# Two rings of PSUM banks in attention: small uses moved to other slots and to the single banks, and a slot's units issued apart

## The chip, the core and the metric

One core of a Trainium2 chip runs the kernel. Its engines are TensorE (PE, matrix products into PSUM), VectorE (DVE), ScalarE (ACT), GpSimd (POOL) and SyncE (SP, which issues most DMA). Each works through its own list of instructions in the order in which the code issues them, and waits for the others at semaphores. The metric is the device time of one execution in microseconds (us).

## What is computed

Eight sequences of 512 tokens with 128 features go through differential attention and then through a layer with eight experts, each followed by a residual sum and a layer norm. The parts that matter here are the attention and the way to the choice of an expert:

```python
s = jnp.einsum('bthd,bshd->bhts', q, k) * scale          # 32 score maps, head dimension 4
s = jnp.where(mask[None, None], s, jnp.finfo(s.dtype).min)
p = jax.nn.softmax(s, axis=-1)
...
attn = attn1 - lambda_full * attn2
rms = jnp.sqrt(jnp.mean(attn * attn, axis=-1, keepdims=True) + EPS)
attn = attn / rms * rms_w
...
x = _layernorm(x + attn @ Wo)
logits = x @ router_w + router_b                         # one of 8 experts for each token
max_ind = jnp.argmax(route, axis=1)
y = jax.nn.silu(a) * g @ w2[e]
```

## The kernel before

**Phases and slots.** The attention runs in 34 phases g. Each of the first 32 phases takes two of a sequence's eight key heads, so four phases make a batch (one sequence). A phase has nine slots t. In a slot PE makes two things. The first is the scores of phase g in natural order (`nat_mask` lays the causal mask into a bank, `nat_part` adds the products), two units of 512 columns into one double bank of PSUM, a pair. VectorE takes the row maxima of a pair in one instruction (L1329, 128 x 1024). The second is the scores of phase g - 2 transposed (`st_mask`, `st_part`), with the maxima already subtracted through three more rows, two units into two single banks. ScalarE takes each of them through one exponential (L911). A unit is made of masks on 32 rows and products on 24 or 27 rows, in halves of 64 columns, so the natural units of a slot lie on one half of PE's row groups and the transposed ones on the other. In the same slots PE multiplies the probabilities of phase g - 2 or g - 3 by v (L715, called a pass below). Pass 0 stands in slot 3, pass 1 in slot 5, 2 in 6, 3 in 7, 4 in 8, 5 in slot 0 of the next phase, 6 and 7 together in its slot 1. Slots 2 and 4 have none. When pass 7 is done, ScalarE copies the sums out (`ot`, L965) ahead of the exponentials of slot 2.

**Small uses.** All other products of PE are small uses that borrow a bank in some slot: `turn_max` (slot 2) and `turn_ot` (slot 4) in each phase; q, q2, k, k2 and v of a later batch; and in a chain for each finished batch `turn_attn`, `wo`, `turn_x1`, `router`, `rank`. The tables PAIR_USES, BATCH_USES, CHAIN and CHAIN_SHORT (the last but one batch) hold phase lag and slot. PE does a use behind the scores of its slot and ahead of its passes. `wo`, `router` and `rank` are emptied by VectorE (FOR_DVE), the others by ScalarE. JOBS tells after which unit VectorE does the small vector work of the chain.

**Rings.** The two pairs form one ring, three single banks another. Whatever is written next in a ring waits until the entry that many places back has been emptied (`nat_wait`, `st_wait`). A use for VectorE takes a whole pair, a use for ScalarE a single bank. So scores that follow a use wait for a later emptying than they otherwise would: without a use the second transposed unit waits for the first exponential of the slot before, behind one use it waits for the second.

**Order in a slot.** `scores` issues masks and products of both kinds alternately, natural and transposed, first all masks of the four units, then the products. PE starts its work in order, so natural products stand behind a mask that waits for a single bank.

**Beside it.** POOL rotates the next batch's x (`turn`), splits q and k, normalises, and in `sort` scatters a batch's rows into their experts' regions with four indirect DMAs (L1164, slot 6 of the phase with lag 12). After the phases comes the expert stage, which the change doesn't touch but for a wait at its start.

Of the kernel before, what the change touches and what calls it, by code (L numbers as in the profile page):

```python
# [50 lines left out]
NC = len(CH)  # L51
# [50 lines left out]
def outs_before(j, par):  # L102
# [13 lines left out]
BATCH_USES = [(6, "q", -4), (8, "q2", -4), (2, "k", -3), (6, "k2", -3), (2, "v", -2)]  # L116
# [4 lines left out]
CHAIN = {"turn_attn": (8, 8), "wo": (9, 8), "norm": (10, 3), "turn_x1": (10, 8), "router": (11, 2),  # L121
         "chances": (11, 6), "rank": (12, 2), "sort": (12, 6)}
CHAIN_SHORT = {"turn_attn": (8, 2), "wo": (8, 4), "norm": (8, 5), "turn_x1": (9, 1), "router": (9, 3),
# [10 lines left out]
JOBS_SHORT = {"stats": (8, 9), "choose": (9, 7), "chance": (9, 12), "place": (9, 13)}  # L134
# [43 lines left out]
def rings():  # L178

    nat, st, nat_out, st_out = {}, {}, 0, 0  # L180
    nat_at, st_at = [], []
    for g in range(PHASES):
        for t in range(NC):
            if g < NS:
                nat["max", g, t] = len(nat_at)
                nat_out += 1
                nat_at.append(nat_out)
            if 0 <= g - LAG < NS:
                for u in (2 * t, 2 * t + 1):
                    st["exp", g - LAG, u] = len(st_at)  # L190
                    st_out += 1
                    st_at.append(st_out)
            for name, n in uses(g, t):
                if name in FOR_DVE:
                    nat[name, n] = len(nat_at)
                    nat_out += 1
                    nat_at.append(nat_out)
                else:
                    st[name, n] = len(st_at)
                    st_out += 4 if name == "v" else 1  # L200
                    st_at.append(st_out)
    return nat, st, nat_at, st_at


NAT_NO, ST_NO, NAT_OUT, ST_OUT = rings()
# [3 lines left out]
def build(nc, xT, x, wq, wv, wo, lam, rms, router_w, router_b, w12, c_rope, c_sign, c_ident, c_mask, c_tri, c_iota,  # L209
          c_rows, c_pad, out):  # L210
    with ExitStack() as ctx:
# [185 lines left out]
        s_sfree = sem("s_sfree")  # L397
        s_pv = sem("s_pv")
# [52 lines left out]
        def st_wait(eng, no):  # L451

            if no >= ST_RING:
                eng.wait_ge(s_sfree, ST_OUT[no - ST_RING])

        def place(name, n):
# [3 lines left out]
            if name in FOR_DVE:  # L460
                return nat_b[NAT_NO[name, n] % NAT_RING][:, 0:512], s_nat, NAT_NO[name, n], s_nfree
            return st_b[ST_NO[name, n] % ST_RING], s_st, ST_NO[name, n], s_sfree

        def emptied(eng, name, n):
# [3 lines left out]
            elif name in FOR_DVE:  # L468
                eng.wait_ge(s_nfree, NAT_OUT[NAT_NO[name, n]])
# [149 lines left out]
        def _(pe):  # L619
# [52 lines left out]
            def scores(g, t):  # L672
# [8 lines left out]
                for u in (2 * t, 2 * t + 1):  # L681
                    if has_nat:
                        if u % 2 == 0:
                            nat_wait(pe, NAT_NO["max", g, t])
                        nat_mask(g, u)
                    if has_st:
                        st_wait(pe, ST_NO["exp", g - LAG, u])
                        st_mask(g - LAG, u)
                order = [0] if i == 0 else [1] if i == NB else [0, 1] if 2 * i > NB else [1, 0]
                for second in order:  # L690
                    for u in (2 * t, 2 * t + 1):
                        if has_nat:
                            m = nat_part(g, u, second)
                            if u % 2 and second == order[-1]:
                                m.then_inc(s_nat, 1)
                        if has_st:
                            m = st_part(g - LAG, u, second)
                            if second == order[-1]:
                                m.then_inc(s_st, 1)
# [36 lines left out]
            def use(name, n):  # L736
# [3 lines left out]
                elif name in FOR_DVE:  # L740
                    nat_wait(pe, no)
# [77 lines left out]
            def turn_x(j):  # L819
                k, n = j // RING, j % RING  # L820

                if j == 0:
                    wait(pe, s_sfree, ST_OUT[-1])
                wait(pe, s_xs[n], 16 * (k + 1))
# [907 lines left out]
```

## Time and profile before

| | us |
|---|---|
| median of 3 runs (684.01 to 688.81) | 688.17 |
| the profiled execution, its own time | 683.32 |
| its span, first to last instruction | 681.5 |
| PE busy with products | 569.8 |
| VectorE busy | 501.4 |
| ScalarE busy | 427.9 |
| first and last row maximum start at | 30.8 and 505.6 |

Times below count from the start of the span. PE's products overlap, so its busy time isn't its peak. The granted clock is the share of PE's full clock that it was given. "Idle before" is the time an engine stood still ahead of an instruction, with the instruction that ended it.

### The profile page before, as it was taken

Reading aid. Unit: us, or ns where it says so; the run is one execution under the profiler, and the core shown is the slowest. Engines: PE = TensorE matmul, PEld = TensorE weight load, DVE = VectorE, ACT = ScalarE, POOL = GpSimd, SP = SyncE. Lnnn points to the kernel's source line nnn. Section 1 sums busy time; section 2 is a strip of 40 time slices with the busy share of each in tenths; the row PEclk is TensorE's granted clock in tenths of the full one; section 3 lists DMA queues with packets and bytes.
Section 4 is the critical chain, followed back from the end, with each engine's and each line's share of the span. In section 5 each row is a group of like instructions: output and inputs, shape, how many; then the busy total and the mean of one; then the engine's idle time right before and its main releaser. Section 6 shows DMA issues by size and latency. Waiting matters only on the chain.

```text
span 681.5 us, 29422 instructions
## 1 busy us (share of the span) xinstructions
PE 569.8 (84%) x12409; PEld 314.9 (46%) x12409; DVE 501.4 (74%) x997; ACT 427.9 (63%) x896; POOL 311.7 (46%) x509
## 2 busy tenths in 40 slices
PE   3188999899988997998899879979997798699983
PEld 1034344344433443443344334433443487599983
DVE  2287988988985895699589858977973488756663
ACT  1105888887876885787588758867876525234432
POOL 3222052463564565266526643531544205735574
PEclk9655999999998998899899889978989899899997
DMA  3514212322411331151123113311105553635580
GB/s 121 164 48 126 70 48 80 90 53 76 109 31 47 105 85 36 44 137 53 44 76 108 29 43 78 93 36 37 45 6 179 160 168 129 193 133 187 186 272 24
DMA packets 44484, 63.85 MB, mean 94 GB/s; under 512 B 13440, under 2 KB 35584, under 8 KB 44080
## 3 DMA queue, kind: packets, MB, share of 16 engines
q1 hardware_dynamic: 38816, 54.38, 27.3%
q0 software_dynamic: 2272, 4.69, 1.9%
q10 hardware_dynamic: 3264, 2.89, 1.3%
q8 instruction: 98, 1.61, 1.0%
q14 instruction: 34, 0.28, 0.1%
HBM read 43.88 MB, written 21.65 MB: 96 GB/s over the span
## 4 chain that ended last, share of the span: by engine, by line
PE 50%; DVE 22%; issue 10%; ACT 8%; POOL 3%; DMA 2%; another core or an unknown queue 2%; ACTq 0%; SPq 0%; POOLq 0%; DVEq 0%
PE bank L715 15%; DVE mr L1329 14%; PE pair L840 7%; ACT work L911 7%; PE pair L629 4%; PE pair L647 4%; PE bank L666 4%; PE bank L629 3%; PE bank L853 3%; PE bank L723 2%; PE bank L726 2%; PE bank L733 1%; PE pair L762 1%; POOL out_dram L1206 1%
## 5 line engine op out<-in xcount | busy, mean ns | idle before, releaser
L1329 DVE TENSOR_REDUCE mr<-pair 128x16 f32<-128x1024 f32 x288 | 345.2, 1217 | 92.6 <-PE pair L647 66.6
L911 ACT ACTIVATE work<-bank 128x512 f32<-128x512 f32 x576 | 313.3, 597 | 100.1 <-PE bank L666 70.8
L715 PE MATMUL bank<-work,v_aug 128*32 128x512 f32 (+7 forms) x2048 | 180.9, 431 | 3.3 <-issue 3.3
L666 PE MATMUL bank<-qd,kd 27*64 27x64 bf16 (+7 forms) x2048 | 131.7, 296 | 1.7 <-issue 1.6
L647 PE MATMUL pair<-kd,qd 24*64 24x512 bf16 (+7 forms) x2048 | 129.6, 307 | 0.2 <-issue 0.2
L629 PE MATMUL bank<-bits 32*64 32x64 bf16 (+2 forms) x2304 | 106.6, 214 | 24.5 <-ACT work L911 15.1
L629 PEld LDWEIGHTS pair<-bits 32*64 32x64 bf16 x2304 | 53.6, 108 | 157.8 <-issue 83.7
L629 PE MATMUL pair<-bits 32*64 32x64 bf16 (+2 forms) x2304 | 93.2, 217 | 30.6 <-DVE mr L1329 16.4
L840 PE MATMUL pair<-xr,wbuf 128*128 128x256 f32 (+1 forms) x368 | 76.5, 363 | 5.9 <-DVE xr L1584 4.4
L1088 POOL CAST msplit<-mt 128x32 bf16<-128x32 f32 x32 | 6.8, 212 | 161.5 <-DVE mt L1339 161.5
L629 PEld LDWEIGHTS bank<-bits 32*64 32x64 bf16 x2304 | 58.7, 105 | 45.4 <-ACT work L911 32.4
L715 PEld LDWEIGHTS bank<-work,v_aug 128*32 128x32 f32 x2048 | 46.8, 110 | 56.0 <-issue 32.5
L840 PEld LDWEIGHTS pair<-xr,wbuf 128*128 128x128 f32 x368 | 63.4, 199 | 14.2 <-DVE xr L1584 5.7
L1022 ACT ACTIVATE sa<-pair 128x256 f32<-128x256 f32 (+1 forms) x92 | 30.7, 350 | 52.5 <-PE pair L840 44.1
L666 PEld LDWEIGHTS bank<-qd,kd 27*64 27x64 bf16 x2048 | 52.5, 110 | 2.2 <-issue 2.1
L1164 POOL DMA_INDIRECT x_sorted<-x_all,pos_u x32 | 31.8, 993 | 43.9 <-DVE pos_u L1419 36.4
L647 PEld LDWEIGHTS pair<-kd,qd 24*64 24x64 bf16 x2048 | 48.3, 112 | 1.1 <-issue 1.1
L1621 DVE TENSOR_TENSOR u_s<-sa,pair 128x256 f32<-128x256 f32 (+1 forms) x92 | 32.6, 376 | 19.3 <-ACT sa L1022 18.5
L1206 POOL DMA_INDIRECT out_dram<-ynorm,row_u x39 | 39.6, 1014 | 9.1 <-issue 8.7
L1060 POOL TENSOR_TENSOR xr<-xt_s,rope 128x512 f32<-128x512 f32 x28 | 34.7, 1271 | 16.8 <-DMA xt_s<-in_xT 16.8
L853 PE MATMUL bank<-wbuf,u_s 128*128 128x128 f32 x312 | 38.6, 275 | 0.0
L1216 POOL TENSOR_TENSOR rstd<-var,half 128x2 f32<-128x2 f32 (+1 forms) x23 | 15.5, 673 | 48.8 <-DVE var L1610 48.6
(204 smaller groups left out, 682.8 us busy)
## 6 DMA issues: line engine op xcount, KB each, us to landing
wbuf<-in_w SPq DMA_DIRECT2D x23, 768.0 KB
qk_parts<-parts SPq DMA_DIRECT2D x90, 128.0 KB, 2.4
kd<-qk_parts SPq DMA_DIRECT2D x64, 96.0 KB
qd<-qk_parts SPq DMA_DIRECT2D x64, 96.0 KB
x_sorted<-in_c_pad SPq DMA_DIRECT2D x9, 390.0 KB, 4.4
xr<-x_sorted SPq DMA_DIRECT2D x16, 130.0 KB
xt_s<-in_xT SPq DMA_DIRECT2D x8, 256.0 KB, 3.8
xn<-in_x SPq DMA_DIRECT2D x7, 256.0 KB, 4.2
```

Of the source, the lines that this page charges most:

```text
L629: pe.matmul(bk[L * c:L * c + L, :].rearrange("p (n t) -> p n t", t=L)[:, first:first + step * (wide - 1) + 1:step, cols], unit_h[lo:lo + L ...
L647: m = pe.matmul(bk[L * c:L * c + L, cols], qd[lo:lo + KROWS, s % 2, second, c, L * n:L * n + L], kd[lo:lo + KROWS, s % 2, second, c, 0:key ...
L666: m = pe.matmul(bk[L * c:L * c + L, cols], kd[lo:lo + KROWS + MAXROWS, s % 2, second, c, L * n:L * n + L], qd[lo:lo + KROWS + MAXROWS, s % ...
L715: m = pe.matmul(pv_b[32 * t:32 * t + 32, L * kb:T], v_aug[:, vb, kv + v, kb, :], cols, start=kb == 0, stop=True, skip_group_check=True)
L840: m = pe.matmul(banks[f][:, h * SLOT:h * SLOT + P * WIDE[j]], wbuf[:, n, h * FFN + f * P:h * FFN + (f + 1) * P], xst[:, n % 2, 0:P * WIDE[j]],
L853: m = pe.matmul(banks[5 + n % 2][:, a * P:(a + 1) * P], u_s[:, n % 2, f, a * P:(a + 1) * P], wbuf[:, n, 2 * FFN + f * P:2 * FFN + (f + 1) ...
L911: nc.scalar.activation(prob[:, pos, r, :], st_b[no % ST_RING][:, :], ACT.Exp, scale=HD ** -0.5).then_inc(s_sfree, 1)
L1060: nc.gpsimd.tensor_tensor(xr[:, i, :], xt_s[:, :], rope[:, i, :], ALU.mult).then_inc(s_xr, 1)
L1164: nc.gpsimd.indirect_dma_start(out=x_sorted, out_offset=bass.IndirectOffsetOnAxis(pos_u[:, n:n + 1], 0), in_=x1_all[:, n, :], in_offset=None)\
L1206: nc.gpsimd.indirect_dma_start(out=out, out_offset=bass.IndirectOffsetOnAxis(row_u[:, j, a:a + 1], 0), in_=ynorm[:, j % 2, a, :], in_offse ...
L1329: V.tensor_reduce(mr[:, s % 2, :, i, i:i + NB], nat_b[no % NAT_RING].rearrange("p (r n t) -> p r n t", r=2, t=L), AX.X, ALU.max)\
L1621: V.tensor_tensor(u_s[:, j % 2, f, 0:cols], sa[:, f, 0:cols], banks[f][:, SLOT:SLOT + cols], ALU.mult)\
```

## The change

The change has three parts. First, `wo`, `router` and `rank` no longer take a pair: they take a single bank of the ring of three, which VectorE empties and counts on a semaphore of its own (`s_dfree`). The pair ring then holds scores alone. Second, some uses move, so that but for one slot no slot holds two: k from slot 2 to 1, v from 2 to 5, turn_attn from 8 to 5, router and rank from 2 to 3, and in the short chain turn_attn from 2 to 1 and wo from 4 to 3. Third, in a slot behind one with a use (in phases 2 to 31), `scores` issues masks and products of the two natural units first and those of the transposed units after them.

```diff
-BATCH_USES = [(6, "q", -4), (8, "q2", -4), (2, "k", -3), (6, "k2", -3), (2, "v", -2)]
+BATCH_USES = [(6, "q", -4), (8, "q2", -4), (1, "k", -3), (6, "k2", -3), (5, "v", -2)]
...
+                st[name, n] = len(st_at)
                 if name in FOR_DVE:
-                    nat[name, n] = len(nat_at)
-                    nat_out += 1
-                    nat_at.append(nat_out)
+                    dve_at[len(st_at)] = len(dve_at) + 1
...
-            if no >= ST_RING:
+            if no - ST_RING in DVE_OUT:
+                eng.wait_ge(s_dfree, DVE_OUT[no - ST_RING])
+            elif no >= ST_RING:
                 eng.wait_ge(s_sfree, ST_OUT[no - ST_RING])
...
-                for second in order:
+                apart = has_nat and has_st and uses(*((g, t - 1) if t else (g - 1, NC - 1)))
+                for nat, st in ((True, False), (False, True)) if apart else ((has_nat, has_st),):
                     for u in (2 * t, 2 * t + 1):
...
+                        if nat:
+                            if u % 2 == 0:
+                                nat_wait(pe, NAT_NO["max", g, t])
+                            nat_mask(g, u)
+                        if st:
+                            st_wait(pe, ST_NO["exp", g - LAG, u])
+                            st_mask(g - LAG, u)
+                    for second in order:
+                        for u in (2 * t, 2 * t + 1):
+                            if nat:
+                                m = nat_part(g, u, second)
...
+                            if st:
+                                m = st_part(g - LAG, u, second)
```

On PE, before, from the end of slot 2 of phase 19 into slot 3 (L746 is turn_max, L771 the router, L629 masks, L647 natural and L666 transposed products; pair0 and pair1 are the pairs, bank4 to bank6 the single banks):

```order
L746 MATMUL bank6<-bits,msplit 96x128
L771 MATMUL pair1<-rw_s,x1t 128x8 x4
L629 MATMUL pair0<-bits 64x2x64 x2
L629 MATMUL pair0<-bits 64x2x32 x2
L629 MATMUL bank4<-bits 64x128 x2
L629 MATMUL bank4<-bits 64x2x32 x2
L629 MATMUL pair0<-bits 64x2x64 x2
L629 MATMUL pair0<-bits 64x2x32 x2
L629 MATMUL bank5<-bits 64x128 x2
L629 MATMUL bank5<-bits 64x2x32 x2
L647 MATMUL pair0<-kd,qd 64x64 x2
L666 MATMUL bank4<-qd,kd 64x64 x2
```

Now, slot 3 of the same phase from its natural products on (every line number is one lower, L716 is the pass):

```order
L646 MATMUL pair0<-kd,qd 64x64 x4
L646 MATMUL pair0<-kd,qd 64x448 x4
L628 MATMUL bank5<-bits 64x128 x2
L628 MATMUL bank5<-bits 64x2x32 x2
L628 MATMUL bank6<-bits 64x128 x2
L628 MATMUL bank6<-bits 64x2x32 x2
L665 MATMUL bank5<-qd,kd 64x64 x2
L665 MATMUL bank6<-qd,kd 64x64 x2
L665 MATMUL bank5<-qd,kd 64x448 x2
L665 MATMUL bank6<-qd,kd 64x448 x2
L770 MATMUL bank4<-rw_s,x1t 128x8 x4
L716 MATMUL bank7<-work,v_aug 32x512 x4
```

All natural work stands ahead of the first transposed mask, and the router has moved from slot 2 and a pair to slot 3 and a single bank, ahead of pass 0.

On PE, before, the end of slot 1 of phase 17 (L715 is passes 6 and 7):

```order
L647 MATMUL pair0<-kd,qd 64x512 x2
L666 MATMUL bank6<-qd,kd 64x512 x2
L647 MATMUL pair0<-kd,qd 64x512 x2
L666 MATMUL bank4<-qd,kd 64x512 x2
L715 MATMUL bank7<-work,v_aug 32x192 x4
L715 MATMUL bank7<-work,v_aug 32x256 x4
L629 MATMUL pair1<-bits 64x128 x2
```

Now, the same place (L724 and L727 are k):

```order
L665 MATMUL bank6<-qd,kd 64x512 x2
L646 MATMUL pair0<-kd,qd 64x512 x2
L665 MATMUL bank4<-qd,kd 64x512 x2
L724 MATMUL bank5<-xr,wq_s 32x256 x4
L727 MATMUL bank5<-xr,wq_s 32x256 x4
L716 MATMUL bank7<-work,v_aug 32x192 x4
L716 MATMUL bank7<-work,v_aug 32x256 x4
```

k's eight products stand between the scores of slot 1 and its double pass; before, they stood behind turn_max in slot 2.

On PE, before, the end of slot 8 of phase 16 (L723 and L726 are q2, L756 is turn_attn):

```order
L647 MATMUL pair0<-kd,qd 64x256 x2
L666 MATMUL bank4<-qd,kd 64x256 x2
L723 MATMUL bank5<-xr,wq_s 32x256 x4
L726 MATMUL bank5<-xr,wq_s 32x256 x4
L756 MATMUL bank6<-ident,dn 128x128 x4
L715 MATMUL bank7<-work,v_aug 32x128 x4
L629 MATMUL pair1<-bits 64x64 x2
```

Now, the end of slot 5 of that phase (L755 is turn_attn):

```order
L665 MATMUL bank5<-qd,kd 64x384 x2
L665 MATMUL bank6<-qd,kd 64x384 x2
L755 MATMUL bank4<-ident,dn 128x128 x4
L716 MATMUL bank7<-work,v_aug 32x448 x4
L628 MATMUL pair0<-bits 64x2x64 x2
```

turn_attn has left the slot of q2 and stands in slot 5, ahead of pass 1.

## Rows read from the trace of the kernel before

**Rows 1.** The page: PE's busy time, and the costliest group of VectorE (busy, mean, idle)
```profile
PE 569.8 (84%) x12409; PEld 314.9 (46%) x12409; DVE 501.4 (74%) x997; ACT 427.9 (63%) x896; POOL 311.7 (46%) x509
L1329 DVE TENSOR_REDUCE mr<-pair 128x16 f32<-128x1024 f32 x288 | 345.2, 1217 | 92.6 <-PE pair L647 66.6
```

**Rows 2.** Timeline of ScalarE, phase 17, slot 4 (start, duration, what, idle before)
```profile
283.47 1.08 ACT L911 ACTIVATE work<-bank 128x512 f32<-128x512 f32 x2 [0.37 <-PE bank L666]
```

**Rows 3.** Timeline of PE, phase 17, pass 0 and slots 4 to 6
```profile
281.93 1.07 PE L715 MATMUL bank<-work,v_aug 128*32 128x512 f32 x8
282.92 0.24 PE L629 MATMUL pair<-bits 32*64 32x128 bf16 x2
...
283.38 0.66 PE L752 MATMUL bank<-ident,ot 128*128 128x128 f32 x4
...
284.61 0.24 PE L629 MATMUL bank<-bits 32*64 32x128 bf16 x2 [0.20 <-ACT work L911]
...
285.03 0.96 PE L715 MATMUL bank<-work,v_aug 128*32 128x448 f32 x8
285.92 0.24 PE L629 MATMUL pair<-bits 32*64 32x128 bf16 x2
```

**Rows 4.** Timeline of VectorE, phase 17, slots 3, 5 and 6
```profile
282.06 1.23 DVE L1329 TENSOR_REDUCE mr<-pair 128x16 f32<-128x1024 f32 x1 [1.09 <-PE pair L647]
...
285.13 1.22 DVE L1329 TENSOR_REDUCE mr<-pair 128x16 f32<-128x1024 f32 x1 [0.39 <-PE pair L647]
286.51 1.23 DVE L1329 TENSOR_REDUCE mr<-pair 128x16 f32<-128x1024 f32 x1 [0.16 <-PE pair L647]
```

**Rows 5.** Timeline of PE, phase 32, slot 5: transposed units alone, then pass 1
```profile
513.31 0.28 PE L629 MATMUL bank<-bits 32*64 32x128 bf16 x8
...
513.74 0.58 PE L715 MATMUL bank<-work,v_aug 128*32 128x448 f32 x4
```

**Rows 6.** Timelines of PE and ScalarE, phase 17: double pass, copy ot, k's products
```profile
278.25 0.96 PE L715 MATMUL bank<-work,v_aug 128*32 128x192 f32 x16
...
280.46 0.64 PE L723 MATMUL bank<-xr,wq_s 128*32 128x256 f32 x8 [0.59 <-ACT work L911]
...
281.46 0.24 PE L629 MATMUL pair<-bits 32*64 32x128 bf16 x2
...
279.31 0.60 ACT L965 ACTIVATE ot<-bank 128x512 f32<-128x512 f32 x1
```

**Rows 7.** Timelines of ScalarE and VectorE, phase 18: v's copies, maximum of slot 4
```profile
295.77 1.65 ACT L918 ACTIVATE v_aug<-bank 64x256 f32<-64x256 f32 x4 [0.56 <-PE bank L733]
...
298.62 1.23 DVE L1329 TENSOR_REDUCE mr<-pair 128x16 f32<-128x1024 f32 x1 [1.04 <-PE pair L647]
```

**Rows 8.** Timelines of phase 19: router, exponentials of slot 2, maximum of slot 4
```profile
308.65 1.06 PE L771 MATMUL pair<-rw_s,x1t 128*128 128x8 f32 x8 [0.21 <-DVE mr L1329]
...
308.19 1.10 ACT L911 ACTIVATE work<-bank 128x512 f32<-128x512 f32 x2
...
311.84 1.22 DVE L1329 TENSOR_REDUCE mr<-pair 128x16 f32<-128x1024 f32 x1
```

**Rows 9.** Timeline of VectorE, phase 12: maximum of slot 3, behind rank
```profile
197.79 1.22 DVE L1329 TENSOR_REDUCE mr<-pair 128x16 f32<-128x1024 f32 x1 [0.56 <-PE pair L647]
```

**Rows 10.** Timelines after the scatters of phase 16: turn_attn, first maximum of phase 17
```profile
274.35 1.12 PE L756 MATMUL bank<-ident,dn 128*128 128x128 f32 x4
...
276.89 1.22 DVE L1329 TENSOR_REDUCE mr<-pair 128x16 f32<-128x1024 f32 x1 [2.64 <-PE pair L647]
```

**Rows 11.** Stretches: length, busy of PE, PEld, DVE, ACT, POOL, granted clock, DMA
```profile
66.00:209.40 143.40, 128.13 (x3755) 59.06 (x3753) 123.71 (x155) 118.39 (x239) 64.75 (x110) 1.00 0.26 71
260.60:264.00 3.40, 3.40 (x76) 1.69 (x76) 2.55 (x5) 2.41 (x6) 0.83 (x1) 0.50 0.04 9
...
451.70:465.40 13.70, 11.88 (x204) 4.97 (x200) 7.09 (x10) 6.46 (x13) 3.99 (x4) 0.50 0.08 25
```

**Rows 12.** Timeline of PE, phase 33: turn_x1 waits for POOL
```profile
520.37 0.63 PE L767 MATMUL bank<-ident,x_all 128*128 128x128 f32 x4 [0.59 <-POOL x_all L1152]
```

More of the change, by code:

```diff
@@ L115 @@
 PAIR_USES = [(2, "turn_max", 1), (4, "turn_ot", 3)]
-BATCH_USES = [(6, "q", -4), (8, "q2", -4), (2, "k", -3), (6, "k2", -3), (2, "v", -2)]
+BATCH_USES = [(6, "q", -4), (8, "q2", -4), (1, "k", -3), (6, "k2", -3), (5, "v", -2)]
 FOR_DVE = ("wo", "router", "rank")
-CHAIN = {"turn_attn": (8, 8), "wo": (9, 8), "norm": (10, 3), "turn_x1": (10, 8), "router": (11, 2),
-         "chances": (11, 6), "rank": (12, 2), "sort": (12, 6)}
-CHAIN_SHORT = {"turn_attn": (8, 2), "wo": (8, 4), "norm": (8, 5), "turn_x1": (9, 1), "router": (9, 3),
+CHAIN = {"turn_attn": (8, 5), "wo": (9, 8), "norm": (10, 3), "turn_x1": (10, 8), "router": (11, 3),
+         "chances": (11, 6), "rank": (12, 3), "sort": (12, 6)}
+CHAIN_SHORT = {"turn_attn": (8, 1), "wo": (8, 3), "norm": (8, 5), "turn_x1": (9, 1), "router": (9, 3),
                "chances": (9, 4), "rank": (9, 6), "sort": (9, 7)}
@@ L133 @@
         "place": (12, 8, 3)}
-JOBS_SHORT = {"stats": (8, 9), "choose": (9, 7), "chance": (9, 12), "place": (9, 13)}
+JOBS_SHORT = {"stats": (8, 8), "choose": (9, 7), "chance": (9, 12), "place": (9, 13)}
 def jobs_at(g, u):
@@ L180, in rings @@
     nat, st, nat_out, st_out = {}, {}, 0, 0
-    nat_at, st_at = [], []
+    nat_at, st_at, dve_at = [], [], {}
     for g in range(PHASES):
@@ L397, in build @@
         s_sfree = sem("s_sfree")
+        s_dfree = sem("s_dfree")
         s_pv = sem("s_pv")
@@ L468, in emptied @@
             elif name in FOR_DVE:
-                eng.wait_ge(s_nfree, NAT_OUT[NAT_NO[name, n]])
+                eng.wait_ge(s_dfree, DVE_OUT[ST_NO[name, n]])
             else:
@@ L680, in scores @@
                     wait(pe, s_mrow[(g - LAG) % SUPER], MAXED * ((g - LAG) // SUPER + 1))
[L681 to L688, printed above, removed]
                 order = [0] if i == 0 else [1] if i == NB else [0, 1] if 2 * i > NB else [1, 0]
-                for second in order:
+                apart = has_nat and has_st and uses(*((g, t - 1) if t else (g - 1, NC - 1)))
+                for nat, st in ((True, False), (False, True)) if apart else ((has_nat, has_st),):
                     for u in (2 * t, 2 * t + 1):
[L692 to L699, printed above, removed]
+                        if nat:
[9 more added lines that the diff above has]
+                                m = nat_part(g, u, second)
+                                if u % 2 and second == order[-1]:
+                                    m.then_inc(s_nat, 1)
+                            if st:
+                                m = st_part(g - LAG, u, second)
+                                if second == order[-1]:
+                                    m.then_inc(s_st, 1)
             def pv(s, step):
@@ L739, in use @@
                     wait(pe, s_tfree, no)
-                elif name in FOR_DVE:
-                    nat_wait(pe, no)
                 else:
@@ L823, in turn_x @@
                     wait(pe, s_sfree, ST_OUT[-1])
+                    wait(pe, s_dfree, len(DVE_OUT))
                 wait(pe, s_xs[n], 16 * (k + 1))
```

11 lines of the change are left out of this document (4 added, 7 removed).

## The prediction

> **What bounds the kernel now.** I read the page first for the balance of the engines, then the stretch of 34 phases (30.8 to 538 us) slot by slot in the timeline, engine beside engine, then the granted clock by stretches. The rest of the span, the expert stage, holds no edit. Over the span PE is busy 569.8 us, VectorE 501.4, ScalarE 427.9 [rows 1]: no engine alone is full. VectorE sat idle 92.6 us ahead of its 288 row maxima, 66.6 of it until PE's products came [rows 1]. So the phases are a round trip between three nearly full engines, and what counts is which wait ends last in a slot.
>
> A slot that follows a single use shows the round trip. In phase 17 ScalarE's two exponentials of slot 4 run from 283.47 for 1.08, to 284.55 [rows 2]. PE's next scores stop for them: the masks of the second single bank start at 284.61 behind a wait for ScalarE, pass 1 of the probabilities times v follows at 285.03, and the scores of slot 6 come at 285.92 [rows 3]. VectorE's maximum of slot 5 starts at 285.13 after 0.39 of idle, that of slot 6 at 286.51 after 0.16 [rows 4]. The loop is: end of the exponentials, 0.48 to pass 1, 0.89 of pass, 0.59 from scores to maximum. VectorE is a guest in it.
>
> **Edit 1, VectorE's units first.** In slot 5 VectorE would get its pair while PE still waits for 284.55, so the 0.39 goes. But the maximum of slot 6 hangs on pass 1 and on the transposed scores ahead of it, which still wait for the same exponentials. The 0.39 reappears ahead of slot 6: I cost it at 0. Cover gone (if VectorE set the pace there), it would be worth 0.39 in each of the 29 slots that follow turn_ot, 11 us.
>
> The price of the split: 32 products together take 0.46 from the first mask at 282.92 to the next work at 283.38 [rows 3]; 16 transposed ones alone take 0.43 (513.31 to 513.74) [rows 5]. The two halves use different row groups, so the second can start once the first has been issued. From below the split costs nothing, from above a whole second burst, 0.43. Halves of the array do run side by side in that 0.46, so the value is near the lower end: 0.12, the masks and the shorter of the two products ahead of the last one. The new tables make 119 such slots; 59 of them (slots 3 and 5) mostly wait for ScalarE anyway. Of the other 60 most are behind VectorE or are counted in the replays below; I add 0.5 us in all.
>
> **Edit 2, k from slot 2 to slot 1.** Now slot 2 holds turn_max and k, and k's products wait 0.59 for a bank (280.46) [rows 6]; VectorE loses 1.09 ahead of 282.06 [rows 4]. In slot 1 k (280.46 to 281.46, 1.0 us) stands ahead of the double pass, 0.90 from 278.25. (From here on I replay a slot: each piece keeps its duration and starts when the last thing that it waits for has ended.) k to 279.25, pass to 280.15, ScalarE's copy ot (0.60; it waits for that pass, now at 279.31) to 280.8, exponentials of slot 2 to 281.9, pass 0 at 282.4 instead of 281.93 [rows 3, 6]. That is 0.45 later. It counts for six of the seven k (the first comes ahead of any exponential): +2.7.
>
> **Edit 3, v from slot 2 to 5, the router from 2 to 3.** v's bank is copied in four pieces, 1.65 us, and the exponentials of slot 3 stand behind them; VectorE loses 1.04 ahead of 298.62 [rows 7]. In slot 5 the same 1.65 lies beside VectorE's jobs of that slot (the reciprocals of weigh, about 1 us), and VectorE ends the phase some 0.9 earlier, ScalarE and PE only 0.2. The router's products (308.65, 1.06) lie in slot 2, which has no pass [rows 8]. In slot 3 they stand between the scores and pass 0 (0.99 long, 281.93 to 282.92 [rows 3]): scores at 309.3 when the exponentials of slot 2 end, router from 309.75 to 310.75, pass to 311.75, maximum of slot 4 about 312.3, against 311.84 now [rows 8]. So PE sets the pace where VectorE did, the lead of 0.9 is used up, and the phase ends 0.25 later. Five batches have both (+1.25), two v alone (-0.7 each), one the router alone (+0.3): +0.15.
>
> **Edit 4, rank out of the pair ring, turn_attn from slot 8 to 5.** rank's products wait for one maximum, and the next scores for the one after it, with rank in the pair between; VectorE idles 0.56 and starts slot 3 at 197.79 [rows 9]. Out of the pair ring the scores wait for neither, and the 0.56 goes: -0.56. turn_attn in slot 5 puts a transpose like turn_ot's (0.66 from 283.38 [rows 3]) into the loop above: +0.66, and slot 6 stands about where it stood. Behind slot 6 come the four scatters of a batch, in which all engines crawl; the edit doesn't shorten them. After them PE is alone on the path: q2, then turn_attn (274.35, 1.12, twice its usual time), then pass 4; VectorE waits 2.64 until 276.89 [rows 10]. About 1.1 goes there. Net -1.0 in five batches: -5.0.
>
> **The clock.** From 66 to 209.4 us the granted clock is 1.00. Two stretches at the lower level (0.50: 1.2 GHz, not 2.4) begin right behind a slot with rank and its idle PE: 260.6 for 3.4 us, 451.7 for 13.7 [rows 11]. Half of the latter would have come by the scatters, as in the other batches. So some 10.3 us may go. Half the clock loses at most half of it, at least nothing where VectorE sets the pace; I take a quarter, and that one of two is avoided: -1.3 (bounds -5.1 and 0).
>
> **The end of the phases.** In phases 32 and 33 turn_attn, wo and rank move up. wo (eight products, as long as the router's) now lies behind turn_ot in slot 4. In the new table wo and rank both stand in slot 3 ahead of pass 0, and the transposed scores of slot 4 wait until VectorE has emptied wo. By the same replay VectorE's sum res comes 1.3 earlier and PE's passes 1.5 later. turn_x1 waits 0.59 for x_all at 520.37 [rows 12]; that cover is eaten, and 0.9 to 1.5 remain. But x_all itself comes 0.8 earlier. I take +1.0 (bounds -1.3 and +2).
>
> **The sum.** +0.5 +2.7 +0.15 -5.0 -1.3 +1.0 = -1.95, about -2. The profiled execution took 683.3 us (span 681.5), so 681.3 of its kind. Its time lies 4.9 under the median of the runs shown, 688.2; from there it is 686.2. I predict 684, between the two and nearer to the median.
>
> **Rivals.** *Faster.* VectorE sets the pace, and ready pairs are all it lacked. For it: the 66.6 us are waits for products of pairs, and the edit issues just these first. Against it: [rows 2 to 4], where VectorE waits for the pass and not for the order. If half of the 66.6 lies behind uses, that is 33; half of it, with the clock's full 5.1, gives 661, the whole of it without the clock 650.
>
> *Slower.* The split bursts don't overlap. Place: the 60 slots where PE arrives with nothing to wait for. Price: 0.43 each [rows 5], 26 us at most, 13 at half. It decides as soon as a split burst takes over 0.6 from its first mask to the next work; below, the waits for ScalarE cover it. For it: PE is busy for most of the span. Against it: a burst of 32 takes 0.03 more than one of 16. At half price: 683.3 - 2 + 13 = 694 of its kind, 699 from the median.
>
> The Trainium skill (TensorE: Matmul & The Clock Gate, the part on packing small matmuls) states that the gain of small tiles grows with their number: 3.07 times for four tiles, 6.32 for nine. By that rule a burst with half the tiles in flight takes nearly twice as long for the same work, and the sum would go by the slower rival's upper end, 60 x 0.43. The trace agrees in part: bursts on all tiles cost hardly more than bursts on half of them [rows 3, 5].
>
> *Nothing moved.* The uses were spread, but each landed beside a pass, so what the doubled slots lost the new ones lose: that is the forecast's own core, with the clock and turn_attn left out: +4.35, 688 of its kind and 692 from the median; with one of the two, between.
>
> **How the numbers follow.** Forecast with its neighbour (nothing moved): 0.55, own range 676 to 692. Faster rival: 0.27, 650 to 676. Slower: 0.18, 692 to 709. Leaving out the outer two fifths of each rival (0.18) gives 668 to 696. About 1% is what a measurement here tells from no change. Over 1% faster: the faster rival and a fifth of the forecast's share, 0.38. Over 1% slower: most of the slower rival, 0.15. Within: 0.47.
>
> **What would show it.** Edit 1: in slot 5 the idle ahead of the maximum is gone and stands ahead of slot 6. Split: first mask to the next work 0.55 to 0.65 where nothing is waited for. k: the copy ot a microsecond later after slot 1. Router: PE without a gap in slots 3 and 4 of phase 19, VectorE idle ahead of slot 4. rank: scores of slot 3 half a microsecond to one earlier. turn_attn: slot 0 of the phase after the scatters a microsecond earlier. Clock: no lower level outside the scatters and the two ends. I am wrong if VectorE's idle ahead of its maxima falls far below 92.6 us, or if the split bursts take 0.8.

## The result, and the profile after

The changed kernel takes 696.24 us (median of 26 runs, 689.26 to 704.1) against 689.55 for the kernel before on the same chip (26 runs, 682.5 to 696.18): ratio 1.0096, interval 1.0067 to 1.0125. It is about 1% slower; forecast were 684 us and a small gain. Ratios, here and below, use the fast runs alone, those at most 1.5% above the fastest of their kernel.

The page of the changed kernel, PE's busy time and the two costliest groups of VectorE and ScalarE (busy, mean, idle before), against [rows 1]:

```profile
PE 599.9 (86%) x12409; PEld 329.0 (47%) x12409; DVE 502.1 (72%) x997; ACT 428.2 (62%) x896; POOL 311.7 (45%) x509
...
L1329 DVE TENSOR_REDUCE mr<-pair 128x16 f32<-128x1024 f32 x288 | 343.9, 1217 | 102.4 <-PE pair L646 71.0
L911 ACT ACTIVATE work<-bank 128x512 f32<-128x512 f32 x576 | 313.5, 596 | 117.7 <-PE bank L665 94.4
```

PE does the same products and is busy 30 us longer; VectorE and ScalarE do the same work and both wait longer for it (102.4 us, 92.6 before; 117.7, 100.1 before). A second profile of the kernel before, which comes at the end of the experiments, makes the steps smaller (PE 580.9, waits of 98.5 and 105.7) but not their direction. So PE has become slower, and that is where to look.

**What went as the steps said.** VectorE's timeline after, phase 17, slots 0 to 6 (x2 are two maxima in a row):

```profile
282.05 2.45 DVE L1329 TENSOR_REDUCE mr<-pair 128x16 f32<-128x1024 f32 x2 [1.29 <-PE pair L646]
...
285.54 2.35 DVE L1329 TENSOR_REDUCE mr<-pair 128x16 f32<-128x1024 f32 x2 [1.04 <-PE pair L646]
...
288.83 2.35 DVE L1329 TENSOR_REDUCE mr<-pair 128x16 f32<-128x1024 f32 x2 [0.94 <-PE pair L646]
...
291.83 1.22 DVE L1329 TENSOR_REDUCE mr<-pair 128x16 f32<-128x1024 f32 x1 [0.64 <-PE pair L646]
```

The 0.39 ahead of slot 5 [rows 4] is gone (slot 5 is the second of the two from 288.83) and 0.64 stands ahead of slot 6, where 0.16 stood. The 1.09 ahead of slot 3 is gone and 1.04 stands ahead of slot 2, behind k in slot 1. After the scatters slot 0 waits 1.29, not 2.64 [rows 10] (2.18 in the second profile before).

**What didn't.** The router's slot in phase 27, where the clock is high, all engines in one timeline (from the router, L770, to the next exponentials):

```profile
445.88 1.06 PE L770 MATMUL bank<-rw_s,x1t 128*128 128x8 f32 x8
...
446.87 1.06 PE L716 MATMUL bank<-work,v_aug 128*32 128x512 f32 x8
...
447.86 0.26 PE L628 MATMUL pair<-bits 32*64 32x128 bf16 x4
...
448.35 0.66 PE L751 MATMUL bank<-ident,ot 128*128 128x128 f32 x4
...
448.42 1.22 DVE L1329 TENSOR_REDUCE mr<-pair 128x16 f32<-128x1024 f32 x1 [0.56 <-PE pair L646]
...
448.56 1.08 ACT L911 ACTIVATE work<-bank 128x512 f32<-128x512 f32 x2 [1.55 <-PE bank L665]
```

In slot 2 the router lay where PE would have waited [rows 8]. In slot 3 it stands in one piece with pass 0, 445.88 to 447.86, while ScalarE has nothing for 1.55 us (0.38 in phase 19 before). Phases 11 and 27 are 1.13 us longer each (a phase counts from its first maximum to that of the next). In phases 15, 19 and 23, which hold a router too, the clock falls as well. Stretches of the changed kernel (columns as in [rows 11]); those from 316.4 and 381.2 begin in slot 3 of phases 19 and 23:

```profile
66.00:77.40 11.40, 11.31 (x202) 3.68 (x201) 6.51 (x7) 7.00 (x14) 0.91 (x4) 0.50 0.37 102
77.40:210.50 133.10, 123.51 (x3485) 58.79 (x3482) 113.35 (x144) 110.08 (x223) 62.69 (x105) 1.00 0.24 65
...
316.40:319.80 3.40, 3.40 (x74) 1.60 (x68) 1.83 (x7) 1.32 (x3) 0.06 (x1) 0.50 0.06 16
381.20:388.00 6.80, 6.80 (x88) 2.61 (x87) 4.07 (x10) 2.88 (x6) 1.80 (x6) 0.50 0.05 10
```

In these two PE is busy throughout, VectorE 54 and 60% of the time. At the start, too, the lower level (1.2 GHz) lasts to 77.4 us, not to 66.

### The profile page after: what moved, and what is told of

The parts are those of the page before. It is cut to its first block, busy times and chain, and to the rows that moved or that the text cites. A ratio compares the mean times of both kernels' runs of the same rounds, so it can differ in the third digit from the quotient of the medians.

```text
span 694.8 us, 29422 instructions
## 1 busy us (share of the span) xinstructions
PE 599.9 (86%) x12409; PEld 329.0 (47%) x12409; DVE 502.1 (72%) x997; ACT 428.2 (62%) x896; POOL 311.7 (45%) x509
## 4 chain that ended last, share of the span: by engine, by line
PE 60%; DVE 17%; issue 8%; ACT 7%; DMA 3%; POOL 2%; another core or an unknown queue 1%; ACTq 0%; SPq 0%; POOLq 0%; DVEq 0%
PE bank L716 19%; DVE mr L1329 9%; PE bank L665 6%; PE pair L840 6%; ACT work L911 6%; PE pair L628 5%; PE pair L646 4%; PE bank L628 4%; PE bank L853 3%; PE bank L724 2%; PE bank L727 2%; PE bank L751 1%; PE bank L770 1%; PE bank L734 1%; PE bank L761 1%
## 5 line engine op out<-in xcount | busy, mean ns | idle before, releaser
L1329 DVE TENSOR_REDUCE mr<-pair 128x16 f32<-128x1024 f32 x288 | 343.9, 1217 | 102.4 <-PE pair L646 71.0
L911 ACT ACTIVATE work<-bank 128x512 f32<-128x512 f32 x576 | 313.5, 596 | 117.7 <-PE bank L665 94.4
L716 PE MATMUL bank<-work,v_aug 128*32 128x512 f32 (+7 forms) x2048 | 190.1, 453 | 0.5 <-issue 0.5
L665 PE MATMUL bank<-qd,kd 27*64 27x512 bf16 (+7 forms) x2048 | 135.6, 303 | 2.0 <-issue 2.0
L628 PE MATMUL bank<-bits 32*64 32x64 bf16 (+2 forms) x2304 | 113.5, 216 | 23.9 <-ACT work L911 15.7
L628 PEld LDWEIGHTS pair<-bits 32*64 32x64 bf16 x2304 | 49.7, 108 | 163.8 <-DVE mr L1329 85.0
L628 PE MATMUL pair<-bits 32*64 32x64 bf16 (+2 forms) x2304 | 88.2, 219 | 30.1 <-DVE mr L1329 15.9
L628 PEld LDWEIGHTS bank<-bits 32*64 32x64 bf16 x2304 | 62.2, 107 | 53.9 <-ACT work L911 40.9
L840 PE MATMUL pair<-xr,wbuf 128*128 128x256 f32 (+1 forms) x368 | 74.0, 355 | 5.0 <-DVE xr L1584 3.7
L716 PEld LDWEIGHTS bank<-work,v_aug 128*32 128x32 f32 x2048 | 49.1, 113 | 51.0 <-issue 28.2
L840 PEld LDWEIGHTS pair<-xr,wbuf 128*128 128x128 f32 x368 | 61.6, 194 | 12.8 <-DVE xr L1584 4.5
L1022 ACT ACTIVATE sa<-pair 128x256 f32<-128x256 f32 (+1 forms) x92 | 30.7, 350 | 49.5 <-PE pair L840 37.5
L1164 POOL DMA_INDIRECT x_sorted<-x_all,pos_u x32 | 31.8, 993 | 44.7 <-DVE pos_u L1419 37.2
L646 PEld LDWEIGHTS pair<-kd,qd 24*64 24x64 bf16 x2048 | 47.8, 114 | 3.2 <-issue 3.2
L1060 POOL TENSOR_TENSOR xr<-xt_s,rope 128x512 f32<-128x512 f32 x28 | 34.7, 1270 | 16.9 <-DMA xt_s<-in_xT 16.9
L853 PEld LDWEIGHTS bank<-wbuf,u_s 128*128 128x128 f32 x312 | 36.7, 192 | 0.1
```

The source lines that it names most:

```text
L628: pe.matmul(bk[L * c:L * c + L, :].rearrange("p (n t) -> p n t", t=L)[:, first:first + step * (wide - 1) + 1:step, cols], unit_h[lo:lo + L ...
L646: m = pe.matmul(bk[L * c:L * c + L, cols], qd[lo:lo + KROWS, s % 2, second, c, L * n:L * n + L], kd[lo:lo + KROWS, s % 2, second, c, 0:key ...
L665: m = pe.matmul(bk[L * c:L * c + L, cols], kd[lo:lo + KROWS + MAXROWS, s % 2, second, c, L * n:L * n + L], qd[lo:lo + KROWS + MAXROWS, s % ...
L716: m = pe.matmul(pv_b[32 * t:32 * t + 32, L * kb:T], v_aug[:, vb, kv + v, kb, :], cols, start=kb == 0, stop=True, skip_group_check=True)
L840: m = pe.matmul(banks[f][:, h * SLOT:h * SLOT + P * WIDE[j]], wbuf[:, n, h * FFN + f * P:h * FFN + (f + 1) * P], xst[:, n % 2, 0:P * WIDE[j]],
L853: m = pe.matmul(banks[5 + n % 2][:, a * P:(a + 1) * P], u_s[:, n % 2, f, a * P:(a + 1) * P], wbuf[:, n, 2 * FFN + f * P:2 * FFN + (f + 1) ...
```

## The experiments

Two numbers stand beside each ratio: the mean granted clock over all runs of a version (before it, the kernel before in the same comparison), and from its one profile the length of five phases with a router (11, 15, 19, 23, 27) with their time at the lower level. "Banks" are the single banks for `wo`, `router` and `rank`, "order" is VectorE's units first, "chain" the places of turn_attn, router, rank and the short chain.

| version | ratio, interval | clock before, here | router phases, us (low) |
|---|---|---|---|
| before, two profiles | 1 | 0.903 to 0.908 | 69.0 (6.8), 67.5 (0) |
| order alone | 0.9963, 0.9925 to 1.0000 | 0.903, 0.904 | 67.7 (0) |
| banks alone | 0.9846, 0.9791 to 0.9902 | 0.903, 0.918 | 69.2 (6.8) |
| banks, turn_attn in 5 | 0.9835, 0.9794 to 0.9876 | 0.908, 0.924 | 69.6 (6.8) |
| banks, turn_attn and v in 5 | 0.9805, 0.9744 to 0.9866 | 0.904, 0.917 | 69.9 (0) |
| all but order and router | 0.9851, 0.9801 to 0.9900 | 0.904, 0.918 | 70.9 (3.4) |
| banks, router in 3 | 1.0038, 0.9968 to 1.0109 | 0.904, 0.888 | 77.7 (34.7) |
| all but order | 0.9990, 0.9949 to 1.0031 | 0.903, 0.905 | 80.8 (34.1) |
| banks, order | 0.9959, 0.9925 to 0.9994 | 0.908, 0.907 | 74.6 (20.5) |
| all but chain | 0.9991, 0.9955 to 1.0027 | 0.908, 0.904 | 77.8 (31.1) |
| all but router | 1.0013, 0.9970 to 1.0057 | 0.903, 0.901 | 72.7 (10.2) |
| all but k, v | 1.0099, 1.0060 to 1.0137 | 0.908, 0.886 | 84.4 (41.0) |
| the change, two profiles | 1.0096, 1.0067 to 1.0125 | -, 0.896 | 77.0, 77.7 (13.7 each) |

Edits are against the changed kernel where nothing else is said; of the tables only the entries that differ are shown.

**Router back in slot 2.**

```diff
-"router": (11, 3)
+"router": (11, 2)
```

> The changed kernel with the router product alone back in slot 2 (still in a single bank). Two theories. 'Beside a pass': the router, which the change puts into slot 3 where a pass of four stands too, makes TensorE the pace setter there (before the next maxima VectorE idles 1.4 to 2.0 us in slot 4) and its clock falls behind it; then the phases that hold a router (11, 15, 19, 23, 27), which are 1.1 to 2.1 us longer than before, lose most of that, the low clock behind the router goes, and the time comes down by 5 to 9 us: ratio to the kernel before 0.997 to 1.003. 'Order': what costs is the order of the 119 slots behind a use (VectorE's units first), wherever the uses stand; then those phases stay 1 to 2 us longer than before and the ratio stays at 1.007 to 1.012.

Ratio 1.0013, 0.8% under the change: the placement carries most of the loss, but the router phases stay 4 to 5 us longer than before, with 10.2 us at the lower level.

**Old order.**

```diff
-apart = has_nat and has_st and uses(...)
+apart = False
```

> The changed kernel with every slot issued interleaved as before (VectorE's and ScalarE's units mixed); tables and banks as changed. 'Order': the split is the cost, so all phases get shorter, the time comes down by 6 or more and the ratio to the kernel before is 1.000 or lower. 'Beside a pass': the placement is the cost and the order only moves idle between VectorE and ScalarE; the phases with a router stay 1 to 2 us longer than before, the idle of about 0.4 us comes back ahead of the maxima of slot 5 and goes ahead of slot 6, and the ratio is 1.007 to 1.015.

0.9990, 1.1% under the change. Both theories hold in part: the order costs as well, and the router phases are long without it (80.8 us, in a profile of its longest run, 697.6; 77.7 with the banks and the router in 3). In phase 17 0.39 is back ahead of slot 5 and 0.16 ahead of slot 6, as expected.

**Order alone,** in the kernel before (the rest of the loop is as in the change).

```diff
+apart = has_nat and has_st and uses(...)
+for nat, st in ((True, False), (False, True)) if apart else ((has_nat, has_st),):
```

> The kernel before with the order of units alone: in a slot behind a use VectorE's two units come first, then ScalarE's two; tables and banks stay. 'Order': this carries the loss, ratio 1.006 or higher, and every phase is longer by 0.2 us or more. 'Beside a pass': no loss without the new places, ratio 0.997 to 1.003; the idle ahead of slot 5 (0.39 us before) moves to slot 6.

0.9963: no loss. In phase 17 the 0.39 ahead of slot 5 is gone and 0.64 stands ahead of slot 6, as in the change. The order costs only together with something else.

**Banks alone:** old tables, old order.

```diff
-(1, "k", -3), (5, "v", -2); "turn_attn": (8, 5); "router": (11, 3); "rank": (12, 3)
+(2, "k", -3), (2, "v", -2); "turn_attn": (8, 8); "router": (11, 2); "rank": (12, 2)
-CHAIN_SHORT: "turn_attn": (8, 1), "wo": (8, 3); JOBS_SHORT: "stats": (8, 8)
+CHAIN_SHORT: "turn_attn": (8, 2), "wo": (8, 4); JOBS_SHORT: "stats": (8, 9)
-apart = has_nat and has_st and uses(...)
+apart = False
```

> The kernel before with the banks alone: wo, router and rank go to ScalarE's single banks and no longer to a pair of banks of VectorE's; tables and order stay. By my own step (rank out of the pair gives 0.56 us per batch, router about as much) the ratio is 0.994 to 0.998. If the single banks make those products wait for the exponentials instead, it is 1.000 to 1.006 and the phases with router and rank are longer than before by 0.5 us or more each.

0.9846: a gain of 1.5%, far more than I gave it. The profile tells from where. Stretches around rank in phases 16 and 28 (slots 2 to 5), first the kernel before in a second profile, then the banks alone:

```profile
260.20:267.00 6.80, 6.80 (x128) 2.88 (x128) 3.33 (x6) 2.89 (x6) 2.41 (x3) 0.50 0.03 8
...
454.70:458.10 3.40, 3.19 (x72) 0.96 (x72) 1.47 (x3) 1.09 (x2) 0.00 (x0) 0.50 0.06 11
```

```profile
258.00:267.00 9.00, 8.04 (x247) 4.07 (x245) 8.08 (x13) 7.02 (x15) 6.19 (x7) 1.00 0.12 31
447.00:453.00 6.00, 5.62 (x161) 2.62 (x161) 5.62 (x10) 4.49 (x11) 0.00 (x0) 1.00 0.06 13
```

In slots 2 to 5 of the phases with rank the three profiles with rank in a pair show 10.2 to 10.4 us at the lower level each; this version shows none. The twenty slots take 28.1 us in all, against 35.9 to 36.6. PE around rank, phase 16, the kernel before and then the banks alone:

```profile
257.92 0.19 PE L776 MATMUL pair<-chosen,tri 128*128 128x32 bf16 x1 [0.69 <-DVE mr L1329]
259.05 0.24 PE L629 MATMUL pair<-bits 32*64 32x128 bf16 x2 [0.84 <-DVE mr L1329]
```

```profile
259.57 0.19 PE L775 MATMUL bank<-chosen,tri 128*128 128x32 bf16 x1 [0.48 <-ACT work L911]
```

The wait behind rank is gone and the one ahead of it is shorter. The other phases, where the clock stays up, are about as long as before (phase 19: 13.42 us, 13.38 before). The Trainium skill (TensorE: Matmul & The Clock Gate, section on psum-queue depth-cycling) describes a kernel that cycles through PSUM banks, in which the engine idles briefly between groups, and whose clock swings between its two levels for that. By that rule PE's idle around rank brought the falls and its removal took them away; at this place the trace agrees.

**Old places, with the new banks and order.** The first four lines of the diff above; `apart` stays.

> The banks and the order as changed, all uses in their old slots (no table changed). 'Places': the loss comes with the new slots, so the time stays near that of the banks alone, ratio 0.983 to 0.993, TensorE's mean granted clock near 0.915, and the first stretch at the low clock ends at 66 us as before. 'Order in single banks': the order of units costs once router and rank leave VectorE's pairs (with the pairs it cost nothing); then the ratio is 0.998 or higher and the clock falls to 0.905 or below.

0.9959, between the two ranges. Against the banks alone the order costs 1.1% (intervals added as squares: 0.5 to 1.8), and the clock goes from 0.918 to 0.907. Timeline of PE and of ScalarE in phase 19, around the router (slot 2):

```profile
306.31 1.06 PE L770 MATMUL bank<-rw_s,x1t 128*128 128x8 f32 x8 [0.59 <-ACT work L911]
```

```profile
305.64 1.11 ACT L911 ACTIVATE work<-bank 128x512 f32<-128x512 f32 x2
...
308.00 1.09 ACT L911 ACTIVATE work<-bank 128x512 f32<-128x512 f32 x2 [1.10 <-PE bank L665]
```

The router needs the bank of the first of these exponentials; PE waits 0.59 for it (0.44 with the banks alone, 0.21 for a pair [rows 8]).

**k and v back in slot 2.**

```diff
-(1, "k", -3), (5, "v", -2)
+(2, "k", -3), (2, "v", -2)
```

> The changed kernel with the projections k and v back in slot 2; router, rank, turn_attn and the last batch's chain as changed. If the new slots of k and v make the stretch at the low clock at the start longer (it ended at 66.0 us before, at 77.4 us after), it ends at 66 us again, and the 3.5 us that phases 1 to 3 lost come back; k gives 0.5 us per batch and v takes 0.7: together about -3 us, ratio 1.003 to 1.007. If the order of units makes the start longer, it still ends at 77 us or later and the ratio is 1.008 to 1.013.

1.0099: nothing won, at a lower mean clock than the change's (0.886). One of the nine runs took 981 us for no reason that shows, with a recorded clock of 1.00; neither number holds it. The low start stayed (54.6 us), so it isn't due to these two. k's new slot costs 0.42 a phase (0.53 in the change, 0.11 with the order alone).

**Chain back;** k in 1 and v in 5 stay, the short chain is as before.

```diff
-"turn_attn": (8, 5); "router": (11, 3); "rank": (12, 3)
+"turn_attn": (8, 8); "router": (11, 2); "rank": (12, 2)
```

> The changed kernel with router and rank back in slot 2, turn_attn in slot 8 and the last batch's chain as before; only k in slot 1 and v in slot 5 stay, with the banks and the order. 'Places': router in slot 3 beside a pass was the largest loss, so the ratio is 0.990 to 0.998, and the low clock at the start still ends at 77 us. 'Order in single banks': 1.003 or higher. By my own step on turn_attn (0.44 us per batch gained in slot 5) this version would be 2 us slower than the one with the router alone back in slot 2, 1.004.

0.9991, between the two ranges, just above that of 'places', and 1% under the change: what the router's place cost comes back, what the order costs stays. The first stretch at the lower level ended at 73.9 us, not at 77, and the 2 us that I expected over the version with the router alone back (1.0013) don't show.

**Banks alone, turn_attn in 5** (against the banks alone).

```diff
-"turn_attn": (8, 8)
+"turn_attn": (8, 5)
```

> The banks alone, with turn_attn in slot 5 in place of 8; old order, all other places old. My own step: 0.44 us per batch gained, 2 us in all: ratio 0.980 to 0.984. 'Beside a pass': slot 5 holds a pass of four too, TensorE falls behind there, each phase with turn_attn is 0.5 to 1.5 us longer than with the banks alone and the clock falls behind it: ratio 0.988 to 0.998.

0.9835: a use beside a pass costs nothing here. The five phases with the scatters and the ones behind them are 4.3 us shorter in all than with the banks alone, by one profile each and with the same time at the lower level; the ratios can't tell the two apart.

**The same, and v in 5.**

```diff
-(2, "v", -2)
+(5, "v", -2)
```

> The banks as changed, old order, turn_attn in slot 5 and v in slot 5, all other places old. Phases 6, 10, 14 and on, where nothing disturbed them, were 0.7 us shorter in the interleaved version with v in slot 5 than in the kernel before. If that holds here, 7 phases give 4.9 us on top of the version with turn_attn in slot 5 alone (0.9835): ratio 0.974 to 0.980. If v in slot 5 makes TensorE late as the router in slot 3 did, its clock falls in those phases and the ratio is 0.984 or higher.

0.9805, the lowest ratio of all, though its interval overlaps that of the banks alone. The v phases are 0.5 to 0.9 us shorter than before, as expected; the ratio lies between the two ranges and its interval reaches into both. Its page:

```profile
PE 569.6 (84%) x12409; PEld 315.9 (47%) x12409; DVE 503.0 (74%) x997; ACT 426.9 (63%) x896; POOL 311.3 (46%) x509
...
L1329 DVE TENSOR_REDUCE mr<-pair 128x16 f32<-128x1024 f32 x288 | 346.2, 1219 | 81.0 <-PE pair L646 53.5
```

VectorE waits 81.0 us ahead of its maxima, the least of all.

**All but order and router.**

```diff
-"router": (11, 3)
+"router": (11, 2)
-apart = has_nat and has_st and uses(...)
+apart = False
```

> The changed kernel with the old order and the router back in slot 2; the rest of the changed places and the banks stay. 'Router in slot 3': it alone carries what the interleaved version (0.999) lost against the banks alone (0.985): ratio 0.982 to 0.988, and the low clock in the phases with a router falls from 34 us to 10 or less. 'Other places' (k, rank, the last batch's chain): the ratio stays at 0.994 or higher.

0.9851: the router's slot alone is what the version with the old order lost; the other places together cost nothing that these runs can tell (0.9846 with the banks alone, within 0.7%).

**Banks alone, router in 3** (against the banks alone).

```diff
-"router": (11, 2)
+"router": (11, 3)
```

> The banks alone (0.985) with the router in slot 3 in place of 2: old order, all other places old. 'Beside a pass': the router in slot 3 costs by itself, 1 us per phase undisturbed and 2 or more where the clock falls behind it: ratio 0.992 to 0.997. 'Only with the new order': slot 3 costs nothing with the units interleaved: 0.983 to 0.987.

1.0038, 1.9% over the banks alone for one number in a table, more than either theory gave. Phase 19 of it, the timelines of PE, ScalarE and VectorE, and the stretches behind three of its routers (phases 11, 15 and 19):

```profile
318.10 1.06 PE L770 MATMUL bank<-rw_s,x1t 128*128 128x8 f32 x8
...
319.09 1.07 PE L716 MATMUL bank<-work,v_aug 128*32 128x512 f32 x8
...
320.09 0.31 PE L628 MATMUL pair<-bits 32*64 32x128 bf16 x2
...
320.94 1.08 ACT L911 ACTIVATE work<-bank 128x512 f32<-128x512 f32 x2 [1.70 <-PE bank L665]
...
320.98 1.23 DVE L1329 TENSOR_REDUCE mr<-pair 128x16 f32<-128x1024 f32 x1 [0.67 <-PE pair L646]
```

```profile
187.00:200.60 13.60, 13.60 (x272) 5.13 (x268) 10.77 (x22) 8.11 (x16) 7.70 (x19) 0.50 0.14 40
255.30:265.50 10.20, 10.20 (x224) 4.11 (x220) 7.44 (x14) 5.93 (x12) 5.00 (x13) 0.50 0.02 5
320.10:333.70 13.60, 13.60 (x272) 5.16 (x268) 10.80 (x23) 8.11 (x16) 7.67 (x19) 0.50 0.12 33
```

Phase 23, where the clock stayed up, is 0.5 us longer than phase 19 of the banks alone; the three with these stretches are 2.7 to 3.2 us longer than before. The slot's own cost is the small part, the clock behind it the large one.

**Old order in slots 0 to 3 of the router phases alone** (base: old places).

```diff
-apart = has_nat and has_st and uses(...)
+apart = has_nat and has_st and uses(...) and not (g % SUPER == 3 and t < 4)
```

> The banks and the order as changed with all uses in their old slots (0.9959), and the old order kept in the slots 0 to 3 of the phases with a router. 'Lead': with VectorE's units first, ScalarE's exponentials come later against the maxima, and the router, which now stands in ScalarE's banks, waits longer for one of them (TensorE 0.59 us idle ahead of it, against 0.44 with the banks alone); the clock falls behind that. Then the 0.44 come back, those phases are again as long as before, their low clock goes from 20 us to 7 or less, and the ratio is 0.985 to 0.991. 'Everywhere': the order costs in all phases; the ratio stays at 0.994 to 0.998.

0.9950 (0.9889 to 1.0010), clock 0.904 as before. PE still waits 0.58 ahead of the router. The time at the lower level in these phases did fall, from 20.5 to 3.4 us (one profile each), and the ratio did not: my theory of the lead fell.

**The order in one third of its 90 slots** (base: old places; the other two with `t == 5` and `t not in (3, 5)`).

```diff
-apart = has_nat and has_st and uses(...)
+apart = has_nat and has_st and uses(...) and t == 3
```

> The banks as changed, all uses in their old slots, and the new order in the 30 slots numbered 3 alone (behind turn_max, and behind router, rank, k and v, which stand in slot 2). 'Slot 3': two uses stand ahead of it in three phases of four, VectorE's units first leave ScalarE without work longest there, and it carries the loss: ratio 0.993 or higher. 'Spread': a third of the loss, 0.986 to 0.990. If another third carries it: 0.983 to 0.987.

> The same with the new order in the 29 slots numbered 5 alone (behind turn_ot). 'Slot 3' or 'slots 0 and 7' carry the loss: 0.983 to 0.987 here. 'Spread': 0.986 to 0.990. If it sits here: 0.993 or higher.

> The same with the new order in the 31 slots numbered 0 and 7 alone (behind q, q2, k2, turn_attn, wo and turn_x1). 'Slots 0 and 7': ScalarE starts each of these phases later against VectorE, the router and the other uses in its banks come later in all that follows, and the ratio is 0.993 or higher. 'Spread': 0.986 to 0.990. 'Slot 3': 0.983 to 0.987.

0.9897 (0.9846 to 0.9947), 0.9879 (0.9834 to 0.9924) and 0.9910 (0.9871 to 0.9950), with clocks of 0.913, 0.915 and 0.909 against 0.905 before. By the middles each third lies between banks alone and banks with order, 0.3 to 0.6% over the former, which looks like a cost that is spread. The intervals are too wide to show it: none of the three is clear of the banks alone, and the only theory that they rule out is that slot 5 carries the loss by itself (0.993 or higher).

**Both kernels a second time,** unchanged.

> The kernel before, profiled a second time. 'The run': the first stretch at the low clock, 44.4 us in its first profile, comes out several us longer, and the span is nearer to 688 than to 681. 'The program': 44.4 us again. In the phases 11 to 27 the low clock behind the router stays at 7 us or less either way.

> The changed kernel, profiled a second time. 'The run': the first stretch at the low clock (54.6 us) comes out different by 3 us or more. 'The program': 54.6 us again. In the phases 11, 15, 19, 23 and 27 the maxima come 1.1 us later than before where the clock is high, and at least two of the five show the low clock behind the router.

The kernel before came out at a span of 691.4 us, not 681.5: the profile that I forecast from lies at the short end. Its first stretch at the lower level was 44.4 us again. That of the changed kernel was 58.0, not 54.6:

```profile
20.00:78.40 58.40, 42.77 (x763) 18.27 (x763) 36.72 (x42) 18.39 (x39) 14.71 (x24) 0.50 0.38 106
```

The router phases agree between the two profiles of each kernel to 1.5 us, and the clock fell behind the router in three of the five phases in both of the change.

## Why the prediction was wrong

**The bound: right.** A round trip, in which idle moves and doesn't vanish: the 0.39 went from slot 5 to slot 6, as costed at nothing. The faster rival is out.

**Split price, 0.12 a burst: smaller, and yet the term of +0.5 failed.** From the first mask at 447.86 to the next work at 448.35 a split burst takes 0.49, where a mixed one takes 0.46 [rows 3]; the other split slots 4 of the change give the same 0.49, or 0.79 against 0.76 at the lower level. So the slower rival's mechanism (0.43 a burst) is not what happened: the halves overlap in either order. The Trainium skill (TensorE: Matmul & The Clock Gate, the part on packing small matmuls) ties the gain to the number of tiles in flight; for these bursts 0.49 against 0.46 decides, and the issue order hardly counts. But the order costs 1.1% with the new banks, 7 to 8 us, in two pairs (banks with and without it, the change with and without it), and nothing with the old ones. I priced bursts; what moves with the order is the mean clock (0.918 to 0.907 in the first pair, 0.905 to 0.896 in the second). Why it does is open: neither the lead nor slot 5 alone explains it.

**k, +2.7: right.** 0.42 in six phases, 2.5; the first k lies in the start.

**v and router, +0.15: failed on the slot, on v and on the clock.** The replay had v's lead of 0.9 used up and 0.25 more, 1.15 a router phase, and the measured 1.13 agrees by luck. v's lead was 0.6 in the change, not 0.9 (14.32 to 13.73 in phase 10). With the router alone back in slot 2, phase 11 still takes 13.94, 0.56 over before: there the lead is used up. The slot adds 0.57, twice what I gave it (0.5 with the banks alone). And I gave the clock behind the router no price. I wrote that PE sets the pace there and stopped. In three of five such phases of the change PE then ran at 1.2 GHz through a stretch in which it alone set the pace. What that costs the same phases show: in the two profiles of the change they take 14.5 us where the clock stayed up, 15.4 to 15.7 with 3.4 us at the lower level and 17.2 with 6.8. The five came out 8 to 10 us longer in all than before, where five times 1.13 is 5.7. With the banks alone the same move costs 13 us, of which the slot itself is some 2.5.

**rank, turn_attn and the clock, -5.0 and -1.3: right in kind, too small, and hidden in the change.** With the banks alone the idle behind rank is gone, the falls of the clock there too, and the kernel gains 10.6 us (1.5%), some 8 of them in slots 2 to 5 of rank's phases by the profiles. turn_attn in slot 5 gives 0.9 a batch by one profile, where I had 0.44. In the change, with rank in slot 3, turn_attn in 5 and the order, the same slots take 33.4 to 34.0 us, not 28.1. And the clock gained here (3.4 and 0 us at the lower level in these slots of the change's two profiles) and lost elsewhere.

**The end of the phases, +1.0: upper end or above.** From the first exponential of phase 32 to the last one the change takes 36.1 and 37.2 us, the kernel before 31.9 and 34.4. The versions with the new banks took 35.1 to 37.5, the three profiles with the old ones 31.9 to 34.4; these stretches also held 3 to 19 us at the lower level. The closest pair in that, 34.4 with 13.8 us before and 36.1 with 14.6 in the change, differs by 1.7; what of it is the banks and what the clock isn't settled.

**The sum.** The banks alone give 1.5%, 10.6 us. On top of them the new places cost 1.4%, 9.5 to 9.9 us, with the old order (0.9846 to 0.9990) as with the new one (0.9959 to 1.0096), and the order costs 1.1%, 7.3 to 7.8 us, in the old places as in the new ones. So the two add up, and with the gain they make the 6.7 us measured. In the 28 runs of the change with a clock on record a mean clock lower by 0.01 goes with a span 4.3 us longer; 0.905 before (mean of the later comparisons) against 0.896 makes some 4, over half of the loss. That is a fit: no run set the clock by itself. The second profiles of the two kernels have about the same time at the lower level, 143.2 us before and 138.9 in the change, and still differ by 5.0, so the clock is not all of it. So two steps failed: the order, +0.5 for what measured 7 to 8 us, and the router's move, +0.15 with v for what cost 6 us (the change against the router back in slot 2) to 13 (banks alone). In both I left out the clock, a term that I let only gain.

## What to carry to other kernels

A change of several parts can hide a gain of 1.5% under larger losses, so run each part alone; here the bank change was the good one. A use costs nothing in a slot in which the engine would wait anyway; beside a long piece of the engine's own it can cost much (the router in slot 3) or nothing (turn_attn in slot 5), so replay that slot first. Where three engines are nearly full, cost a move twice: once at the full clock by replay, and once with the clock at its lower level behind the place that it makes tight.

## What was not expected of the hardware

The falls of the clock follow the program's places, but not every time: behind the router in three of the five phases of the change, in both profiles, though not in the same three. PE idled 0.37 in slot 2 of phases 15 and 19, which show the fall, and 0.37 in 11 and 27, which don't. With the router in slot 2 PE waits 0.59 for it with banks and order, where the clock fell behind four of the five, and 0.58 (in four of the five) with the banks, turn_attn and v in 5, where it fell behind none. Brief idle does not decide these, and what does is open.

The first stretch at the lower level lasted 44.4 us in all five profiles of the kernel before, of the order alone, of the banks alone and of banks with order, and 47.8 to 61.4 in all others. Phases 0 to 6 take 94.5 to 94.8 us in the five, and 98.1 and 98.4 in the change, so some 3.5 us of its loss lie here. Two versions, the banks alone and these with turn_attn in 5, run the same program up to phase 7 and differ there (44.4 and 51.2 us, 2.7 us of time). So it isn't the tables alone; no run told what it is.
